# A graph network kernel: zeroing moved into the walk, row indicators on ScalarE, first-pass logits turned and folded by fours, second pass regrouped

**Profile.** How to read it: one execution, slowest core, us unless ns; L and a number is a source line. 1 busy time by engine, 2 the same in 40 slices (tenths; PEclk the granted TensorE clock), 3 DMA queues, 4 the chain that set the end, 5 groups by cost and what they waited for, 6 DMA issues and landing times. The chain is left out here.

```text
span 5326.5 us, 64941 instructions
## 1 busy us (share of the span) xinstructions
PE 3629.6 (68%) x19959; PEld 1678.4 (32%) x19959; DVE 4044.0 (76%) x8021; ACT 1974.4 (37%) x3932; POOL 1342.9 (25%) x2065
## 2 busy tenths in 40 slices
PE   3555541046388888888888818999999999328246
PEld 1111110011144444444444413444444444112112
DVE  4999993399555555555555588999999999489698
ACT  2888850077222222222222203333333333037155
POOL 0000016600344444444444402222222222200000
PEclk8999985578688988888888958999999999669579
DMA  6333339966233333333333302333333333246344
GB/s 256 140 140 140 140 144 302 346 220 206 70 95 97 94 95 98 99 94 98 94 95 97 95 10 73 90 87 89 90 88 88 90 89 87 78 152 238 121 161 175
DMA packets 359846, 674.12 MB, mean 127 GB/s; under 512 B 71068, under 2 KB 261724, under 8 KB 347856
## 3 DMA queue, kind: packets, MB, share of 16 engines
q1 hardware_dynamic: 317376, 564.72, 33.0%
q0 software_dynamic: 39680, 78.78, 5.7%
q10 hardware_dynamic: 2448, 26.48, 1.2%
HBM read 398.95 MB, written 270.79 MB: 126 GB/s over the span
## 5 line engine op out<-in xcount | busy, mean ns | idle before, releaser
L671 POOL DMA_INDIRECT arena<-h_table,gidx x808 | 762.3, 943 | 860.0 <-DVE gidx L1598 554.3
L1604 DVE TENSOR_TENSOR arena<-banks,arena 128x512 f32<-128x512 f32 x808 | 537.8, 686 | 314.1 <-PE banks L843 157.3
L804 PE MATMUL banks<-arena,lw 128*65 128x512 f32 (+3 forms) x1050 | 458.6, 592 | 260.4 <-DVE lw L1499 133.9
L1730 DVE TENSOR_TENSOR arena<-banks,arena 128x512 f32<-128x512 f32 x808 | 519.2, 684 | 110.9 <-PE banks L944 102.9
L753 PE MATMUL banks<-arena 128*128 128x500 bf16 x1440 | 365.5, 375 | 300.3 <-ACT arena L1090 289.5
L1737 DVE TENSOR_TENSOR arena<-banks,arena 128x512 f32<-128x512 f32 x808 | 536.3, 685 | 0.2 <-PE banks L949 0.2
L1341 DVE TENSOR_SCALAR arena<-arena 128x500 bf16<-128x500 f16 x1440 | 519.0, 663 | 0.2 <-issue 0.2
L849 PE MATMUL banks<-arena 128*64 128x256 f32 x3232 | 482.0, 424 | 0.0
L696 POOL TENSOR_TENSOR arena<-arena 128x72 f32<-128x72 f32 (+1 forms) x808 | 216.2, 299 | 985.1 <-DMA arena<-xs_dump 985.1
L960 PE MATMUL banks<-arena 128*64 128x256 f32 x3232 | 437.9, 392 | 0.5 <-DVE arena L1739 0.5
L949 PE MATMUL banks<-arena 64*128 64x512 f32 x1616 | 435.3, 616 | 0.6 <-DVE arena L1737 0.6
(11 more groups left out here) (282 smaller groups left out, 6754.7 us busy)
## 6 DMA issues: line engine op xcount, KB each, us to landing
arena<-c_flat SPq DMA_DIRECT2D x75, 1562.5 KB, 6.8
slots<-arena SPq DMA_DIRECT2D x90, 1000.0 KB, 3.9
arena<-hs_dump SPq DMA_DIRECT2D x404, 128.0 KB
arena<-mask_rows SPq DMA_DIRECT2D x50, 781.2 KB, 4.3
arena<-in_edge_attr SPq DMA_DIRECT2D x202, 128.0 KB
arena<-placed SPq DMA_DIRECT2D x202, 128.0 KB
xs_dump<-arena SPq DMA_DIRECT2D x202, 128.0 KB
hs_dump<-arena SPq DMA_DIRECT2D x202, 128.0 KB
```

Source lines behind the costliest of these rows:

```text
L671: pool.indirect_dma_start(out=xs[par][:, k * D:(k + 1) * D], out_offset=None, in_=h_table, in_offset=bass.IndirectOffsetOnAxis(ap=gidx[par ...
L804: last = pe.matmul(ps[j][0:rows, 0:n], lw[par][:, 0:rows], ptile[par][:, j * COLS:j * COLS + n], start=isinstance(b, int) and b == 0, stop ...
L1604: V.tensor_tensor(bt[j], ps[5 + j % 2][:, :], h2k[t % 2], ALU.mult).then_inc(bt_sb, 1)
L1730: V.tensor_tensor(dt_[j % 2], ps[3 + j % 2][:, :], xat[q], ALU.mult).then_inc(dt_sb, 1)
```

**Old kernel.**

| | before |
|---|---|
| median time | 5330.07 us |
| profiled execution, own time | 5328.44 us |
| its span | 5326.5 us |
| mean granted TensorE clock | 0.864 |
| PE / DVE / ACT / POOL busy | 3629.6 / 4044.0 / 1974.4 / 1342.9 us |
| L1611 DVE (product in the first pass) idle before, x202 | 353.9 us, of it 206.6 "remote" |
| L1756 DVE (running sum in the second pass) | four of 128x64 a tile |

**Task.**

```python
x = x + _L0_gnn_ref(relu(_layernorm(x)), ...)
# layer 1
def f(W1, W2, W3):                      # once for keys, once for values
    tp = (x_src[:, :, None] * edge_sh[:, None, :]).reshape(n_edges, d * s)
    out2 = gelu(gelu(edge_inv @ W1) @ W2) @ W3
    return concatenate([x_src, tp], -1) * out2
k0, k1 = f(keys)[:, :d], f(keys)[:, d:].reshape(n_edges, d, s)
scal = concatenate([q * k0, einsum('ed,eds,es->ed', q, k1, edge_sh)], -1)
edge_logit = scal @ W_logit             # 4 heads
exp = edge_weight * exp(edge_logit - segment_max(edge_logit, dst)[dst])
alpha = exp / segment_sum(exp, dst)[dst]
edge_v = f(values) * sqrt(relu(alpha))  # per head
node_out = segment_sum(edge_v, dst) @ W_out
...
x = x + _L2_gnn_ref(...); x = x + _L3_gnn_ref(...)
```

**Patch.** At the start the transfers that fill `placed` with zeros leave ScalarE's queue and are issued by SyncE between the stores of the walk, one for every eight steps; VectorE compares the destinations with their neighbours after the first key products. In the walk all four row indicators are made on ScalarE (it made three). In the first pass the logits' product is turned: the weights are stationary, 32 columns wide with one of four places for a tile, the product tile streams, four results go to four column quarters of one bank, and after four tiles one small product folds and turns them; the hidden layer's tile gets a second buffer and its product comes first in a turn; the turned `u` lands in another bank. In the second pass TensorE's order is basis and values 0 and 1, the rest of the previous tile's message, basis and values 2 and 3, the transposes, the first half of the message, the own product (now 128 rows high, zero padded). The turned message goes through ScalarE to SBUF, and GpSimd does the running sum in two operations a column. `xat` and `x0t` get a third buffer.

```diff
-        wl = c1(P).rearrange("p (o n) -> p o n", o=2)
+        wl = c1(2 * P).rearrange("p (q o n) -> p q o n", q=4, o=2)
...
-        h1 = cw(TW)
+        h1 = [cw(TW) for _ in range(2)]
+        lgt = cw(P)
...
-        xat = [c3(TW) for _ in range(2)]
-        x0t = [c3(TW // 2) for _ in range(2)]
+        xat = [c3(TW) for _ in range(3)]
+        x0t = [c3(TW // 2) for _ in range(3)]
...
+                lo = i * CROW
+                if lo < W * D:
+                    n = min(CROW, W * D - lo)
+                    sp.dma_start(placed_v[:, lo:lo + n], zeros[:, 0:n]).then_inc(placed_zeroed, 16)
...
+            for t in range(T):
+                if t + 2 < T:
+                    sp.wait_ge(xa_sb, t + 1)
+                    p2_rows(t + 2, t % 2)
+                if t > 1:
+                    sp.wait_ge(y_ps, t * 5 - 5)
+                    p2_hidden(t, t % 2)
+                if t > 3:
+                    p2_store(t - 4, t % 2)
...
+            def p2_run(t, par):
+
+                pool.wait_ge(msgr_sb, t + 1)
+                at(run_sb, t, pool)
+                at(run_out[par], t // 2 * 16, pool)
+                for c in range(K):
+                    before = run[par][:, (c - 1) * D:c * D] if c else run[1 - par][:, (K - 1) * D:K * D]
+                    summing.do(pool.tensor_tensor(carried, before, same_prev[:, t * K + c:t * K + c + 1].to_broadcast([P, D]), ALU.mult))
+                    step = pool.tensor_tensor(run[par][:, c * D:(c + 1) * D], carried, msgr[:, c * D:(c + 1) * D], ALU.add)
+                    if c < K - 1:
+                        summing.do(step)
+                    else:
+                        step.then_inc(run_sb, 1)
...
+            for t in range(T + 4):
+                if t < T:
+                    p2_xa(t, t % 2)
+                if t > 3:
+                    p2_run(t - 4, t % 2)
...
                 at(h1_sb, t, pe)
+                at(ut_sb, t - 1, pe)
+                at(fold_sb, (t - 5) // 4, pe)
...
             def p1_logits(t):
 
                 pe.wait_ge(prod_sb, t + 1)
+                at(lg_sb, t // 4, pe)
                 for g in range(2):
                     for o in range(2):
-                        last = pe.matmul(ps[0][:, 256 + g * D:256 + (g + 1) * D], prod[t % 2][:, o * (TW // 2) + g * P:o * (TW // 2) + (g + 1) * P], wl[:, o, :],
-                                         start=o == 0, stop=o == 1)
+                        part = 2 * g + o
+                        last = pe.matmul(ps[0][32 * part:32 * part + 32, 0:P], wl[:, t % 4, o, :], prod[t % 2][:, o * (TW // 2) + g * P:o * (TW // 2) + (g + 1) * P],
+                                         start=t % 4 == 0, stop=t % 4 == 3 or t == T - 1)
                 last.then_inc(lg_ps, 1)
 
+            def p1_fold(k):
+
+                pe.wait_ge(lg_sb, k + 1)
+                at(fold_sb, k, pe)
+                pe.matmul(ps[2][:, TW // 2:TW // 2 + 16 * K], lgt, cst[:, C_FOLD:C_FOLD + 16 * K], start=True, stop=True).then_inc(fold_ps, 1)
...
+            for t in range(-1, T + 4):
+                if edge(t + 1):
+                    p1_hidden(t + 1)
                 if edge(t - 1):
                     p1_turned(t - 1)
                 if edge(t):
                     p1_second(t)
-                if edge(t + 1):
-                    p1_hidden(t + 1)
                 if edge(t - 2):
                     kmm(t - 2, 2)
                     kmm(t - 2, 3).then_inc(yk_ps, 1)
-                at(ut_sb, min(t, T), pe)
-                at(lg_sb, t - 3, pe)
                 if edge(t - 3):
                     p1_logits(t - 3)
+                pe.wait_ge(h1_sb, min(t + 2, T))
+                if group_done(t - 4):
+                    p1_fold((t - 4) // 4)
                 if edge(t):
                     p1_transpose(t)
...
+            def p2_basis(t, j):
+
+                at(dt_sb, t * 4 if j < 2 else t * 4 + 2, pe)
+                rows = slice(D * (j % 2), D * (j % 2 + 1))
+                pe.matmul(ps[3 + j % 2][:, :], sel[rows, j, :], sht2[t % 2][rows, :], start=True, stop=True).then_inc(tv_ps, 1)
+
+            def p2_value(t, j):
+
+                at(vt_sb, t * 5 - 1 if j < 2 else t * 5 + 2, pe)
+                rows = slice(j % 2 * D, (j % 2 + 1) * D)
+                pe.matmul(ps[5 + j % 2][:, :], v3[j][rows, :], hv[t % 2][rows, :], start=True, stop=True).then_inc(y_ps, 1)
+
+            def p2_own(t):
+
+                at(vt_sb, t * 5, pe)
+                for half in range(2):
+                    last = pe.matmul(ps[1][half * D:(half + 1) * D, 0:TW // 2], v3[4][:, 0:D],
+                                     hv[t % 2][:, half * (TW // 2):(half + 1) * (TW // 2)], start=True, stop=True)
+                last.then_inc(y_ps, 1)
...
+                        last = pe.matmul(ps[2][k * D:(k + 1) * D, 0:TW // 2], wo[4 + k], vt[4], start=False, stop=True)
+                return last
+
+            def p2_turned(t):
+
+                pe.wait_ge(xa_sb, t + 1)
+                at(xat_sb, t * 2, pe)
+                for g in range(2):
+                    pe.transpose(ps[0][:, (2 + g) * P:(3 + g) * P], x0[t % 2][:, g * P:(g + 1) * P], ident)
+                for g in range(2):
+                    last = pe.transpose(ps[0][:, g * P:(g + 1) * P], xa[t % 2][:, g * P:(g + 1) * P], ident)
+                last.then_inc(xa_ps, 1)
+
+            def p2_back(t):
+
+                pe.wait_ge(msg_sb, t + 1)
+                at(msgr_sb, t, pe)
+                for g in range(2):
+                    last = pe.transpose(ps[7][:, g * P:(g + 1) * P], msgt[:, g * P:(g + 1) * P], ident)
+                last.then_inc(msgx_ps, 1)
+
+            for t in range(-1, T + 2):
+                if 0 <= t - 1 < T:
+                    pe.wait_ge(hidden_in[(t - 1) % 2], ((t - 1) // 2 + 1) * 64)
+                    for j in (0, 1):
+                        p2_basis(t - 1, j)
+                    for j in (0, 1):
+                        p2_value(t - 1, j)
+                if 0 <= t - 2:
+                    pe.wait_ge(vt_sb, t * 5 - 5)
+                    p2_message(2)
+                    p2_message(3)
+                    p2_message(4).then_inc(msg_ps, 1)
+                if 0 <= t - 1 < T:
+                    for j in (2, 3):
+                        p2_basis(t - 1, j)
+                    for j in (2, 3):
+                        p2_value(t - 1, j)
+                if t + 1 < T:
+                    p2_turned(t + 1)
+                if 0 <= t - 2:
+                    p2_back(t - 2)
+                if 0 <= t - 1 < T:
+                    at(msg_sb, t - 1, pe)
+                    pe.wait_ge(vt_sb, t * 5 - 3)
+                    p2_message(0)
+                    p2_message(1).then_inc(half_ps, 1)
+                    p2_own(t - 1)
...
-            act.wait_ge(setup_d, 2)
-            for lo in range(0, W * D, CROW):
-                n = min(CROW, W * D - lo)
-                act.dma_start(placed_v[:, lo:lo + n], zeros[:, 0:n]).then_inc(placed_zeroed, 16)
...
-                for k in range(3):
+                for k in range(KE):
...
-                act.activation(row_hot[r][:, 0:3 * P], apart[r], ACT.Relu, bias=ones[:, 0:1], scale=-1.0).then_inc(left_ready, 1)
+                act.activation(row_hot[r], apart[r], ACT.Relu, bias=ones[:, 0:1], scale=-1.0).then_inc(left_ready, 1)
...
             def keep_logits(t):
 
                 act.wait_ge(lg_ps, t + 1)
-                act.activation(logit[:, bass.ds(t * K, K), :].rearrange("p (g c) h -> p g (c h)", g=2), ps[0][:, 256:256 + P].rearrange("p (g n) -> p g n", g=2)[:, :, 0:8], ACT.Copy).then_inc(lg_sb, 1)
+                at(fold_ps, t // 4, act)
+                act.activation(lgt, ps[0][:, 0:P], ACT.Copy).then_inc(lg_sb, 1)
+
+            def keep_folded(k):
+
+                n = min(4, T - 4 * k) * K
+                act.wait_ge(fold_ps, k + 1)
+                act.activation(logit[:, 4 * k * K:4 * k * K + n, :].rearrange("p c h -> p (c h)"), ps[2][:, TW // 2:TW // 2 + n * 4], ACT.Copy).then_inc(fold_sb, 1)
...
+            for t in range(-1, T + 4):
                 if 0 <= t + 1 < T:
                     p1_hidden(t + 1)
                 if 0 <= t < T:
-                    act.wait_ge(ut_ps, t + 1)
-                if 0 <= t - 3 < T:
+                    p1_second(t, t % 2)
+                if group_done(t - 3):
                     keep_logits(t - 3)
                 if 0 <= t < T:
                     p1_turned(t, t % 2)
+                if group_done(t - 4):
+                    keep_folded((t - 4) // 4)
...
+            def p2_turned(t, r):
+
+                act.wait_ge(xa_ps, t + 1)
+                at(dt_sb, t * 4 - 8, act)
+                for half in range(2):
+                    for k in range(2):
+                        copied = act.activation(xat[r][half * D:(half + 1) * D, k * (TW // 2):(k + 1) * (TW // 2)],
+                                                ps[0][k * D:(k + 1) * D, 0:TW // 2], ACT.Copy)
+                copied.then_inc(xat_sb, 1)
```

(89 more changed lines are left out.)

140 lines of the change are left out of this document (31 added, 109 removed).

**Forecast.** It took ScalarE to become the walk's limit and TensorE to limit the second pass. Terms of 25, 10, 30 and 30 us sum to 95 us off, giving 5235 us, between 5130 and 5325.

**Outcome.** Change in run time: -1.9%.

The changed kernel takes 5230.31 us (median, 5228.39 to 5238.62) against 5334.72 us for the kernel before in the same comparison: a ratio of 0.981, 95% interval 0.980 to 0.982. The profiled executions span 5326.5 us before and 5225.2 us after, 101.3 us less; the mean granted clock went from 0.864 to 0.855.

The account below looks back on a forecast made before the run.

Parts of the forecast that it names:

- its four terms: Time taken off in four stretches: start 25 us, walk 10 us, first pass 30 us, second pass 30 us; sum 95 us.
- The start, -25 predicted: Start: comparison after the first key products, zeroing no longer sharing transfer engines with the loads; 25 us off.
- The walk, -10 predicted: Walk, 360 steps: one VectorE operation fewer, ScalarE becomes the limit near today's pace; 10 us off.
- some 0.4 us: Walk: ScalarE's added time a step for a fourth Abs and longer Relu, with overlap, against 0.34 us of waiting.
- The first pass, -30 predicted: First pass, 8.05 us a tile with TensorE busy 82%: 0.15 us a tile off, 30 us.
- narrower weights shorten TensorE's queue: First pass: turned logits load narrower weights, which may shorten TensorE's queue, though the half product waits for VectorE's product anyway.
- "unexplained stalls": First pass: VectorE's stalls before L1611, which the prediction said would remain; no size of their own.
- The second pass, -30 predicted: Second pass, 6.56 us a tile with TensorE busy throughout: grouping its products takes 0.15 us a tile off, 30 us.
- the joint that the prediction priced: Second pass: four value passes took 1.02 us behind a half-height product, 1.13 behind full height; two or three joints go.
- The feared wait of the second value pair for VectorE: Second pass, strongest slower case: waiting for VectorE's first values, 0.4 us a tile over 202 tiles, adds 81 us, near 5375.

**Why the total was right and its parts were not.**

The prediction gave 5235 us (5130 to 5325) and the kernel took 5230.31. The total is nearly exact by luck: its four terms, -25, -10, -30 and -30 us, were measured as -56, -24, +26 and -49. One has the wrong sign, and the errors of the other three happen to make it good.

**Main cause.** The largest part of the gain is the start, from 103.2 to 46.8 us. With the zeroing alone put back there, the first count was copied at 99.5 us and the kernel took 5282.52 us instead of 5230.31: the zeroing's place is worth 52.7 us of the 56.4. Its 26.48 MB held 62.5% of the transfer engines over the first 100 us, and the loads landed behind them. The Trainium skill, "DMA: Bandwidth & Descriptors", section Specifications, gives 435 GB/s as the ceiling of the fabric to SBUF. By that the transfer engines had nothing left to give; the trace agrees, with a DMA share of 1.02 and 423 GB/s from 10 to 75 us before the change:

```profile
10.00:75.00 65.00, 11.54 (x32) 7.21 (x32) 7.82 (x28) 1.28 (x1) 0.00 (x0) 0.89 1.02 423
```

**The start, -25 predicted.** The mechanism was right, the size was off: the term was taken from VectorE's one wait of 37.3 us for the loads at the comparison. An earlier load, of the destinations, had held VectorE for 31.96 us before that, behind the same zeroing; that wait fell to 7.16 us. Both waits stood in a row, and the start lost most of both.

**The walk, -10 predicted.** ScalarE did become the limit, as said: 636.93 of 638 us busy. The term "some 0.4 us" a step for the fourth Abs and the longer Relu was too large: ScalarE's busy time rose from 531.82 to 636.93 us, 0.29 us in each of 360 steps. With 0.4 us on top of 531.82/360 = 1.48 us a step of ScalarE would have come to 1.88 us, more than the 1.84 before, so that the 10 us taken off did not follow from it. A step went from 1.84 us (VectorE) to 1.78 us (ScalarE), 23.8 us in all.

**The first pass, -30 predicted, +26 measured.** The step that failed is that narrower weights shorten TensorE's queue and so the pass. The logits' stretch did go from 0.95 to 0.36 us a tile, and TensorE's busy time fell by 59 us. But with the old logits put back alone the pass was 37 us shorter and the kernel took 5201.09 us.

Where the time went shows when the pass is cut into turns, from one product of VectorE that the logits read to the next. Of 201 turns, 64 took over 8.5 us before the change and 64 after it. These grew from 10.63 to 11.39 us on average, some 49 us in all; the other 137 fell from 6.80 to 6.63 us, some 23 us in all. With the old logits put back there were 63 long turns of 10.78 us and 138 of 6.68. So the shorter logits did not cost time in the common turn; the loss is in the long ones. Each long turn goes with a fall of the granted clock from 1.0 to 0.5, in it or in the next one; the pass had 62 such falls before and 67 after. They lasted 366 and 458 us in all, and the mean clock went from 0.89 to 0.86.

With the turned logits kept and four products added that load full weights and stream only 16 columns, the falls went from 69 to 20, the long turns from 64 to 19, and the other turns from 6.54 to 7.16 us. The pass went from 1608.3 to 1526.3 us at clock 0.96, the kernel from 5174.39 to 5088.76 us on one chip. So the added work cost some 0.6 us in a turn and won far more by the long turns that it removed. The fold and the new copy, still there in that run, do not force the longer pass; that they cost nothing is not shown. That the clock is the way by which the shorter logits lengthen the long turns is argued from these runs, not measured apart.

The prediction left VectorE's "unexplained stalls" as they were. They are waits for TensorE's results, whose signals came later than the modelled ends of its products, by 3.5 us before and 4.6 us after (medians of these waits). Most of them, 353 of 454 us, lie where the clock's records still show 1.00. So the record does not tell whether a slow TensorE makes the stall or the stall lets the clock fall, and that stays open. The Trainium skill, "TensorE: Matmul & The Clock Gate", Part 1, What's actually happening, says that the throttled clock is the default and activity releases it. The trace agrees as far as it shows: after windows in which TensorE was busy 2.59 and 1.01 of 4 us the granted clock was 0.50.

The rival, that any added TensorE work would pay for itself, fell. Six streamed products a tile raised the clock from 0.86 to 0.91 and lengthened the pass by 107 us; zero products streamed beside every logits product raised it from 0.87 to 0.93 and cost 152 us. Here the falls became no fewer (67 to 85, and 66 to 73), and turns in which the clock's records show 1.00 throughout grew from 6.53 to 7.57 and from 6.37 to 7.71 us (medians), by 1.0 and 1.3 us for work that takes about 0.8 and 1.0 us in TensorE's timeline. Why four weight loads removed most falls and these products did not stays open.

**The second pass, -30 predicted, -49 measured.** The mechanism was right in kind, and the size was off. The prediction said that moving the running sum to GpSimd frees an engine that is not the limit, and that what shortens TensorE is fewer joints between products of half height (64 rows) and full height (128 rows). Both hold. With TensorE's old order kept and the rest of the change made, the pass fell from 1322.7 to 1293.3 us. All of that lies in two of TensorE's steps, each taken from its start to the next one's: the half message before the own product went from 1.014 to 0.914 us and the own product from 0.582 to 0.534, once it was 128 rows high instead of 64. That is 30 us in 202 tiles; every other step stayed the same within 0.002 us, so VectorE's relief shows no gain of its own. No run has the higher product or the sum's move alone.

The new order gave 21.5 us more, 0.11 us a tile. It does not come from the joint that the prediction priced, 1.02 against 1.13 us for a value pair: the pairs still take 1.02 and 1.13. The gain is in the transposes, which now follow each other: the second turn of the rows went from 0.31 to 0.22 us and the message's from 0.37 to 0.31. The feared wait of the second value pair for VectorE costs part of it back, 0.04 us a tile by the next product's start, not 0.4. That wait was also summed wrongly: 5330 + 81 - 25 is 5386 us, and 5376 only with the walk's 10 us taken off too.

With the sum back on VectorE and the new order together the pass took 1409 us: TensorE's transposes of the message then waited for the sum's last step to free their bank, 0.64 us a tile.

**What to carry to other kernels.**

Look at all waits for loads at the start, not the last one only, and move bulk stores that nothing needs soon away from the first loads. Where TensorE's granted clock falls again and again in a stretch, TensorE time saved there need not be time won: read the clock with every change, and sort the turns into long and common ones before crediting a mean. When a run puts back one of several changes, set the limiting engine's steps one by one against the kernel before; a step that moved names the change that made the gain.

**What the runs showed that was not expected.**

Adding weight loads with almost nothing streamed made a pass faster: 0, 2 and 4 such products a tile gave clocks of 0.87, 0.89 and 0.96, 69, 57 and 20 falls of the clock, and passes of 1608.3, 1588.5 and 1526.3 us. Added products that streamed more raised the clock too (0.91, 0.93) and made the pass 107 and 152 us longer.

Padding a product with zero rows made TensorE faster: from 64 to 128 rows, the own product and the product ahead of it took 0.148 us a tile less together, by TensorE's steps; no run changes this alone.

The kernel before took 5334.77 us on one chip and 5269.99 and 5265.77 us on two others. For the changed kernel most of the difference sits in the stage whose clock dips, the first pass (1660.9, 1612.1 and 1608.3 us), while the walk was 638.1 to 638.3 us and the second pass, where the clock stays at 1.00, 1271.8 to 1273.9 us.
